# Message-passing network, last layer: the gates of a group by two broadcast VectorE operations in place of 25 of ScalarE

**Profiler page.** How to read it: one execution, slowest core, us unless ns; L and a number is a source line. 1 busy time by engine, 2 the same in 40 slices (tenths; PEclk the granted TensorE clock), 3 DMA queues, 4 the chain that set the end, 5 groups by cost and what they waited for, 6 DMA issues and landing times. The chain is left out here.

```text
span 17072.7 us, 278583 instructions
## 1 busy us (share of the span) xinstructions
PE 11933.6 (70%) x58162; PEld 10816.2 (63%) x58163; DVE 8543.8 (50%) x22074; ACT 3291.8 (19%) x9767; POOL 12504.8 (73%) x12756
## 2 busy tenths in 40 slices
PE   7787777777666666666433688888833348888884
PEld 6777777777444444444433588888833348888883
DVE  3666666666544444444311355555551125555556
ACT  1111111111212111111111111111123333333332
POOL 4777777776777777777677777777757777777775
PEclk9999999999555555555555555555555555555555
DMA  5444444443333333333211222222211112222221
GB/s 130 100 99 100 100 100 99 101 101 91 88 85 83 85 83 85 83 86 83 53 40 40 59 71 69 73 69 70 68 49 46 46 53 78 75 78 76 76 73 49
DMA packets 1473853, 1320.66 MB, mean 77 GB/s; under 512 B 968883, under 2 KB 1314646, under 8 KB 1473273
## 3 DMA queue, kind: packets, MB, share of 16 engines
q1 hardware_dynamic: 504314, 520.03, 12.0%
q0 software_dynamic: 450320, 493.60, 11.8%
q10 hardware_dynamic: 519148, 306.23, 6.1%
HBM read 903.35 MB, written 415.31 MB: 77 GB/s over the span
## 5 line engine op out<-in xcount | busy, mean ns | idle before, releaser
L1498 POOL DMA_INDIRECT order<-l_msg,l_uring x6250 | 6175.5, 988 | 2060.6 <-issue 1852.4
L1667 PE MATMUL ps<-l_win,l_oht 32*128 x12500 | 2729.7, 413 | 2343.2 <-DVE l_oht L1580 2036.3
L1667 PEld LDWEIGHTS ps<-l_win,l_oht 32*128 32x128 f32 x12500 | 2683.9, 327 | 2384.5 <-issue 2384.5
L487 POOL DMA_INDIRECT l_rows<-btab,l_sd x3125 | 3040.2, 973 | 1120.9 <-issue 1117.0
L1026 POOL DMA_INDIRECT l_rows<-y,l_sd x3125 | 2988.2, 956 | 966.1 <-issue 921.2
L1643 PE MATMUL ps<-l_ordb,l_ohs 128*128 128x49 f32 x13600 | 2998.1, 414 | 200.9 <-PE ps L1667 106.8
L1643 PEld LDWEIGHTS ps<-l_ordb,l_ohs 128*128 128x128 f32 x13600 | 2932.1, 332 | 271.3 <-issue 153.8
L1562 DVE TENSOR_TENSOR acc<-acc,ps 128x49 f32 x7520 | 1533.4, 206 | 1700.3 <-issue 1330.9
L628 PE MATMUL ps<-l_rhs,l_lhs 64*128 x6250 | 1422.0, 424 | 653.8 <-DVE l_rows L564 363.0
L628 PEld LDWEIGHTS ps<-l_rhs,l_lhs 64*128 64x128 f32 x6250 | 1350.9, 328 | 715.2 <-issue 715.2
L643 PEld LDWEIGHTS ps<-l_ohe,l_hid 128*128 128x128 f32 x6250 | 1342.8, 332 | 34.7 <-ACT l_hid L674 30.1
(11 more groups left out here) (255 smaller groups left out, 11003.7 us busy)
## 6 DMA issues: line engine op xcount, KB each, us to landing
l_ordb<-order SPq DMA_DIRECT2D x752, 250.0 KB
order<-l_msg,l_uring POOLq DMA_INDIRECT x6250
order<-l_zero ACTq DMA_DIRECT2D x125, 775.0 KB, 4.5
l_dstb<-ids SPq DMA_DIRECT2D x376, 200.0 KB
l_eat<-in_ea40P SPq DMA_DIRECT2D x125, 600.0 KB
gates<-l_gate ACTq DMA_DIRECT2D x125, 600.0 KB
l_gin<-gates SPq DMA_DIRECT2D x125, 600.0 KB
l_rows<-btab,l_sd POOLq DMA_INDIRECT x3125
```

What stands on the lines that cost most here:

```text
L487: pool.indirect_dma_start(rows[:, t, :], None, d["btab"], bass.IndirectOffsetOnAxis(ap=sd[:, t, 0:1], axis=0)).then_inc(gat[c], 16)
L1498: pool.indirect_dma_start(d["order"], bass.IndirectOffsetOnAxis(ap=uring[:, t:t + 1], axis=0), msg[:, t, :], None).then_inc(sc[c], 16)
L1667: done = t.matmul(look[c][:, j, :], oht[:, c * CE + j * P:c * CE + (j + 1) * P], win[:, ds((w % 2) * SET + c * LW, LW)], start=False, stop ...
```

**Timings so far.**

| | us |
|---|---|
| median of three executions | 17060.47 (17058.01 to 17070.02) |
| profiled execution, its own time | 17074.45 |
| its span | 17072.7 |
| TensorE busy (matmul) | 11933.6 |
| VectorE busy | 8543.8 |
| ScalarE busy | 3291.8 |
| GpSimd busy | 12504.8 |
| VectorE busy, 13600 to 16900 us (fourth layer) | 1718.05 of 3300 |
| ScalarE busy, same stretch | 1071.16 |
| GpSimd busy, same stretch | 2428.07 |

**Computes.**

```python
gate = jax.nn.silu(edge_attr @ W1.T + b1) @ W2.T + b2
adapt_logit = jnp.sum(ei * (ej @ adaptW.T), axis=-1, keepdims=True)
gate = gate + adapt_logit
cw = jnp.where(distances < CUTOFF, 0.5 * (jnp.cos(jnp.pi * distances / CUTOFF) + 1.0), 0.0)
mj = node_mult[dst]
msg = gate * h[dst] * (cw * mj)[:, None]
agg = jax.ops.segment_sum(msg, src, num_segments=N)
tot = jax.ops.segment_sum(mj, src, num_segments=N)
```

**Change tried.** The gates are computed by VectorE for all 25 tiles at once: first `gin + adapt`, then `* cw`, with the per-edge factors broadcast over the 48 features. The operations stand behind the look-up's one-hot matrices and ahead of the late sums. Before, ScalarE computed `gin * cw + cw * adapt` tile by tile, with the coefficients prepared by two small VectorE operations. In the loops of the look-up, which both passes share, VectorE waits once for `look_ready` of all chunks and TensorE once for `look_zero` of all chunks.

```diff
-            cwg = s.sb("cwg", [P, GT])
-            cwa = s.sb("cwa", [P, GT])
-            coef_ready, gate_ready = s.sem("coef_ready"), s.sem("gate_ready")
+            gate_ready = s.sem("gate_ready")
...
-                if gated:
-                    mine = ds(g * GT, GT)
-                    v.tensor_copy(cwg[:, :], r["cw"][:, mine])
-                    v.tensor_tensor(cwa[:, :], r["cw"][:, mine], r["adapt"][:, mine], ALU.mult).then_inc(coef_ready, 1)
                 with dve.Fori(0, rounds) as k:
                     w = before + k
                     m = w * NCH
                     dve.wait_ge(self_nid, w + g + 2)
                     dve.wait_ge(ids_in, (g + 1) * 16)
+                    dve.wait_ge(look_ready, m + NCH)
                     for c in range(NCH):
-                        dve.wait_ge(look_ready, m + c + 1)
                         v.tensor_scalar(oht[:, chunk_edges(c)], dstb[:, ds((g % 2) * GE + c * CE, CE)], nid[:, c:c + 1], None, ALU.is_equal).then_inc(oht_ready, 1)
                     dve.wait_ge(oht_ready, m + NCH)
                     v.tensor_scalar(nid[:, :], nid[:, :], float(WN), None, ALU.add).then_inc(self_nid, 1)
 
+                if gated:
+                    dve.wait_ge(edge_in, (g + 1) * 16)
+                    mine = ds(g * GT, GT)
+                    v.tensor_tensor(gate[:, :, 0:F], gin[:, ds(g % 2, 1), :, :].rearrange("p o t f -> p (o t) f"),
+                                    bc(r["adapt"][:, mine].rearrange("p (t o) -> p t o", o=1), [P, GT, F]), ALU.add).then_inc(gate_ready, 1)
+                    dve.wait_ge(gate_ready, g * 2 + 1)
+                    v.tensor_tensor(gate[:, :, 0:F], gate[:, :, 0:F],
+                                    bc(r["cw"][:, mine].rearrange("p (t o) -> p t o", o=1), [P, GT, F]), ALU.mult).then_inc(gate_ready, 1)
+                    dve.wait_ge(gate_ready, g * 2 + 2)
+
                 def take(c):
                     dve.wait_ge(look_ready, last * NCH + NCH + c + 1)
                     if gated:
-                        dve.wait_ge(gate_ready, g * NCH + c + 1)
                         dve.wait_ge(u_ready, g * NCH + c + 1)
...
                     pe.wait_ge(win_in, (w + 1) * 16 * NCH)
+                    pe.wait_ge(look_zero, g * NCH + NCH)
                     for c in range(NCH):
                         pe.wait_ge(oht_ready, n + c + 1)
-                        pe.wait_ge(look_zero, g * NCH + c + 1)
...
-                def make_gates(c):
-                    for t in range(c * CT, (c + 1) * CT):
-                        done = nc.scalar.activation(gate[:, t, 0:F], gin[:, ds(g % 2, 1), t, :].rearrange("p o f -> p (o f)"), ACT.Identity,
-                                                    bias=cwa[:, t:t + 1], scale=cwg[:, t:t + 1])
-                    done.then_inc(gate_ready, 1)
...
-                if gated:
-                    act.wait_ge(edge_in, (g + 1) * 16)
-                    act.wait_ge(coef_ready, g + 1)
-                    for c in range(NCH):
-                        make_gates(c)
                 begin(0)
```

**Effect.** Change in run time: +0.86%.

The changed kernel takes 17209.79 us (17203.32 to 17215.92), the kernel before 17060.98 us in the same rounds: a ratio of 1.0086, 95% interval 1.0075 to 1.0097, 149 us slower (128 to 165 us by that interval). The profiled execution has a span of 17207.6 us, 134.9 us more than that of the kernel before.

A forecast was written before the change was run, and what follows sets the result against it. The prediction took VectorE to bound the 84 groups reading back, at 32.9 us, 1.1 us over GpSimd. 92 us there plus 13 us at five boundaries made 105 us over 17060 us: 17165 us, range 17105 to 17225.

The forecast's parts named there:

- The direction: Whole kernel: slower with chance 0.80, within 0.2% 0.15, faster 0.05.
- the main mechanism: In the 84 groups reading back, VectorE's added gate operations exceed its 1.48 us slack and pass GpSimd: 92 us.
- VectorE's need: In a group reading back, VectorE needs about 30.3 us before and, with 2.6 us net added, 32.9 us after.
- GpSimd's pace before the change: In a group reading back, 25 scatters at 1.27 us each take GpSimd 31.8 us.
- The difference forecast: In each of 84 groups reading back, VectorE ends 1.1 us over GpSimd: 92 us.
- The term for the first 40 groups: GpSimd keeps its pace there; scatters stretched beside the gates, from 0.97 to 1.11 us, add some 10 us at most.
- The part boundaries: At five part boundaries, where GpSimd has drained, the whole 2.6 us added to VectorE shows: 13 us.
- ScalarE's 8.05 us a group: The 25 ScalarE operations removed from each group, 8.05 us, end level with VectorE's late sums, so they only tie.
- the waits moved from chunk to group: In both layers' look-ups these waits are long met and give nothing.
- The rival: SBUF-only gate operations run at half the estimate, net 1.2 us fits the 1.48 us slack: 17060 us; within 0.2% 0.15.

**Why the prediction was right: VectorE's order, and one term that was far too small.**

- **The direction and the main mechanism held.** The prediction said that VectorE and GpSimd run almost level in the 84 groups that read back, that VectorE had 1.48 us of slack, and that two gate operations put into its order need more than that. After the change VectorE has no idle time before any of the five multiplications (`l_msg`), and those groups take 109.2 us more of the 148 us that the traces differ by in this pass. With the gates' factors copied to PSUM (the memory that holds TensorE's products here) and read from there, which frees GpSimd's scatters but leaves VectorE its work, those groups still took 33.8 us each, 0.2 us of it the copies, and GpSimd paused 1.87 us in place of 0.30 once a group until VectorE had made its first `l_msg`. The main cause of the measured loss is VectorE's order of work in these groups.
- **Its size came out near by two errors that cancel.** VectorE's need was put at 30.3 + 2.6 = 32.9 us a group; it is 33.5 to 33.65. The operations were well sized (1.41 us against 1.39), but with the steps around them they cost more than the 2.6 us net: the stretch from the end of the look-up comparisons to the late sums grew from 15025.06 - 15021.72 = 3.34 us to 15034.39 - 15027.76 = 6.63 us, 3.29 us more, of which the two dropped operations give 0.24 us back: net 3.05. GpSimd's pace before the change was put at 31.8 us; measured it is 32.15 or 32.5 us. The sum took only the gaps that the profile calls issue, 512.2 us. The 36.0 us that it puts down to VectorE's `l_msg` are the same gaps of 0.30 us (118 of them): (1783.3 + 512.2 + 36.0) / 1807 = 1.29 us each, 32.3 us a group. VectorE's need before, worked out from that pace, came out too low with it. The difference forecast was 1.1 us a group, 92 us in all; measured 1.3 us with the boundaries, 109 us.
- **The term for the first 40 groups was the step that failed.** There VectorE waits some 22 us a group before its five `l_msg`, so more work on it costs nothing by its order. The prediction named some 10 us at most, for scatters stretched as beside the comparisons from 0.97 to 1.11 us, and put nothing into its sum. The 40 groups took 38.6 us more. A gate operation reads two tensors in SBUF and lasts 1.41 us; the two scatters that start beside the pair took 1.70 and 1.23 us, 0.99 us more a group or 40 us in all. With one of the two inputs in PSUM the same operations left the scatters at 0.97 us, and the 40 groups fell back to 1278.8 us, near the 1284.3 us of before. That they came out below it is within what the comparisons do: with the waits alone moved, the 40 groups took 1266.5 us, as one scatter was stretched to 1.11 us where two had been stretched to 1.29 us.
- **The same hold-up lies beneath VectorE's order in the reading groups.** With VectorE relieved of half its digit columns, and all the products on TensorE in place, the kernel still took 17202.99 us against 17102.72 us for the kernel before, and a group 32.98 us: there GpSimd alone sets it. In the changed kernel itself GpSimd paused only 0.2 us a group for VectorE, so it needed about 33.3 us of the 33.48 us shown. Only with both relieved did the time fall back, to 17109.25 us. The prediction had one bound for these groups where there were two.
- **The part boundaries cost little extra.** 2.6 us were added for each of five. At the second boundary the three groups from it on took 50.23 + 33.53 + 33.48 us in place of 52.87 + 30.55 + 30.78: 3.0 us more, no more than three ordinary groups lose, and at the three later boundaries 2.2 to 2.9 us more. Only the first, at group 40, cost more: 6.6 us. The two groups behind a boundary show VectorE's own need, as it hardly waits there for another engine: 30.55 and 30.78 us before, 33.53 and 33.48 us after.
- **The sum against the traces.** For the reading groups with their boundaries 92 + 13 = 105 us stood against 109 us; for the first 40 groups nothing stood against 39 us. The total was 44 us low, nearly all of it the second.
- **ScalarE's 8.05 us a group were worth nothing,** as forecast: they ran beside VectorE's own work and ended with it; at most the 0.19 us before the first `l_msg` was theirs. So were the waits moved from chunk to group: alone they gave a ratio of 0.9994 (0.9984 to 1.0003).
- **The rival** (operations on SBUF at half the estimated duration, which would fit into the slack) fell: 1.41 us each.

The rule that a VectorE instruction with two inputs in SBUF contends with a GpSimd instruction that reads SBUF, and that one with at most one such input doesn't, outside the modes that use both of VectorE's ports for one tensor, stands in the Trainium skill, SBUF — State Buffer, section "Who interferes with whom". By that rule, the traces agree: 1.23 to 2.07 us beside two inputs in SBUF, 0.97 us beside one in SBUF and one in PSUM. The port itself isn't seen in a trace; what the runs show is that the place of one input decides.

**What to carry to other kernels.**

Before moving work to another engine, take that engine's shortest idle time inside one period of the loop, not its busy share (VectorE was at 52% in this layer and had 1.5 us of room in 32). Then ask of each operation moved where both inputs lie, if GpSimd sets the pace beside it: here one input in PSUM took 36 to 44 us off the first 40 groups without making the operation shorter. It cost two copies, which the groups that VectorE sets paid for, so the whole kernel gained nothing clear of noise. Where two engines are level, relieve both in one experiment as well, as either one alone shows only part of its cost.

**What the runs showed of the hardware.**

- A `tensor_tensor` of 128x1200 with both inputs in SBUF takes 1408 ns, with the broadcast input in PSUM 1403 to 1404 ns: PSUM costs nothing here.
- An indirect scatter of GpSimd, 0.97 us alone, took 2.07 and 1.23 us beside a pair of the first form, and 2.14 us where it started 0.11 us behind the operation. Its end is fixed by the operation's end: in the changed kernel every one of the 238 recorded scatters that started during a gate operation ended 0.84 or 0.85 us after it (13003.76 + 1.70 = 13005.46 against 13003.21 + 1.41 = 13004.62). So one that starts just behind the operation's start loses most, and the gate operations themselves keep 1.41 us.
- The small `l_nid` operation took 0.38 us in place of 0.16 us in the group shown. With the waits alone moved, and no gates on VectorE, it took 0.39 us too, so the gates aren't needed for it. What lengthened it wasn't tried.
- Scatters beside the look-up comparisons (32x640, one tensor input) took as much as 1.29 to 1.30 us, and the five comparisons then 2.72 us in place of 2.42. What makes them do it, with a single tensor input, wasn't tried.
